# The last gather of a head on 96 partitions, its other 32 rows fetched by SyncE

**Profile.** How to read it: one execution, slowest core, us unless ns; L and a number is a source line. 1 busy time by engine, 2 the same in 40 slices (tenths; PEclk the granted TensorE clock), 3 DMA queues, 4 the chain that set the end, 5 groups by cost and what they waited for, 6 DMA issues and landing times.

```text
span 2696.3 us, 37227 instructions
## 1 busy us (share of the span) xinstructions
PE 1859.3 (69%) x9094; PEld 1408.7 (52%) x9094; DVE 2235.8 (83%) x8408; ACT 1251.4 (46%) x2708; POOL 1987.1 (74%) x2056
## 2 busy tenths in 40 slices
PE   7677887877778888888545565554555665675666
PEld 5455565655566666666433343443434444554554
DVE  5888888888888998889878888888878888888884
ACT  5455555555556665656533332333323334333333
POOL 3777777777777777777777777777777777777774
PEclk8667767776778878878767777777777788788778
DMA  3444444444443443433333333333333333333332
GB/s 92 121 116 119 120 117 120 119 118 120 117 117 111 116 117 113 115 100 102 105 104 107 106 107 104 106 105 104 106 106 107 104 104 107 104 105 104 106 104 66
DMA packets 135983, 292.62 MB, mean 109 GB/s; under 512 B 36848, under 2 KB 69232, under 8 KB 135408
## 3 DMA queue, kind: packets, MB, share of 16 engines
q0 software_dynamic: 98304, 268.57, 34.6%
q1 hardware_dynamic: 37200, 21.60, 2.8%
q10 hardware_dynamic: 288, 0.28, 0.0%
HBM read 289.25 MB, written 1.05 MB: 108 GB/s over the span
## 4 chain that ended last, share of the span: by engine, by line
POOL 38%; issue 25%; DMA 14%; PE 10%; DVE 9%; ACT 3%; POOLq 1%; PEldq 0%; DVEq 0%; ACTq 0%
POOL rows L375 38%; DMA rows<-kv,idx 14%; DVE acc L1155 3%; DVE p_s L1155 3%; PE p_c L832 2%; PE p_o L869 2%; PE p_x L791 1%; PE p_s L858 1%; ACT k_t L465 1%; ACT pt L459 1%; PE p_c L759 1%; DVE idx L1251 0%; DVE best L1189 0%; PE p_c L846 0%; PE p_s L825 0%
## 5 line engine op out<-in xcount | busy, mean ns | idle before, releaser
L375 POOL DMA_INDIRECT rows<-kv,idx x2048 | 1966.8, 960 | 657.5 <-issue 611.3
L1155 DVE SCALAR_TENSOR_TENSOR acc<-rows,wgt,acc 128x256 f32<-128x256 f32 x960 | 461.0, 480 | 149.4 <-DMA rows<-kv,idx 136.8
L1155 DVE SCALAR_TENSOR_TENSOR p_s<-rows,wgt,p_s 128x256 f32<-128x256 f32 x896 | 435.0, 485 | 172.1 <-DMA rows<-kv,idx 162.2
L791 PE MATMUL p_x<-cst,prob 128*128 128x128 f32 x1280 | 282.2, 382 | 383.4 <-DVE x L1301 234.7
L869 PE MATMUL p_o<-pt,v 128*128 128x128 f32 x2560 | 463.5, 348 | 24.7 <-ACT pt L459 24.7
L459 ACT ACTIVATE pt<-p_x 128x512 f32<-128x512 f32 x560 | 324.9, 598 | 290.0 <-PE p_x L791 288.1
L869 PEld LDWEIGHTS p_o<-pt,v 128*128 128x128 f32 x2560 | 426.1, 255 | 57.6 <-ACT pt L459 57.6
L791 PEld LDWEIGHTS p_x<-cst,prob 128*128 128x128 f32 x1280 | 225.9, 202 | 399.9 <-issue 380.1
L858 PE MATMUL p_s<-k_t,q_t 128*128 128x512 f32 x640 | 334.0, 655 | 20.9 <-ACT k_t L447 2.1
L832 PEld LDWEIGHTS p_c<-k_t,pt 128*128 128x128 f32 x1920 | 313.0, 248 | 60.1 <-ACT pt L459 53.1
L832 PE MATMUL p_c<-k_t,pt 128*128 128x32 f32 x1920 | 312.3, 320 | 32.9 <-ACT pt L459 32.7
(11 more groups left out here) (180 smaller groups left out, 2711.8 us busy)
## 6 DMA issues: line engine op xcount, KB each, us to landing
rows<-kv,idx POOLq DMA_INDIRECT x2048, 2.8
v<-adj SPq DMA_DIRECT2D x224, 64.0 KB
v<-adj SPq DMA_DIRECT2D x2, 1024.0 KB, 6.3
out<-x SPq DMA_DIRECT2D x16, 64.0 KB
x<-x SPq DMA_DIRECT2D x2, 384.0 KB, 4.6
rows<-wqpk SPq DMA_DIRECT2D x1, 512.0 KB, 10.7
rows<-keys SPq DMA_DIRECT2D x1, 512.0 KB, 12.4
wq_s<-wq SPq DMA_DIRECT2D x1, 512.0 KB, 12.2
```

The costliest lines, as they stand in the source:

```text
L375: nc.gpsimd.indirect_dma_start(out=rows[:, k, :], out_offset=None, in_=kv, in_offset=bass.IndirectOffsetOnAxis(ap=idx[:, h, k:k + 1], axis=0),
L791: last = nc.tensor.transpose(bank[:, i * P:(i + 1) * P], source[:, (4 * g + i) * P:(4 * g + i + 1) * P], ident)
L1155: ins = nc.vector.scalar_tensor_tensor(total if k == TOPK - 1 else part, rows[:, k, :], wgt[:, h, k:k + 1], part, ALU.mult, ALU.add)
```

**Old kernel.**

- median of 3 runs: 2698.86 us (2693.54 to 2702.29)
- the profiled execution's own time: 2698.11 us, span 2696.3 us
- VectorE (DVE) busy: 2235.8 us, 83%
- GpSimd (POOL) busy: 1987.1 us, 74%
- TensorE (PE) busy: 1859.3 us, 69%
- ScalarE (ACT) busy: 1251.4 us, 46%
- chain that ended last, by engine: POOL 38%, issue 25%, DMA 14%, PE 10%, DVE 9%
- mean granted TensorE clock: 0.77 of full speed

**Reference program.**

```python
kv_scores, indices = _pk(x, Wq_pk, pk_keys)               # (1, 2048, 8, 16): 16 picks of a head
ind = indices + offsets[None, None, :, None]              # head h: rows h * 2**14 ...
k = jnp.einsum('bnhk,bnhkd->bnhd', kv_scores, keys_table[ind])
v = jnp.einsum('bnhk,bnhkd->bnhd', kv_scores, values_table[ind])
sim = jnp.where(causal, jnp.einsum('bihd,bjhd->bhij', q, k), neg)
out = jnp.einsum('bhij,bjhd->bhid', jax.nn.softmax(sim, axis=-1), v)
```

**Change tried.** In tiles 8 to 15 the gather `k = 15` of each head takes partitions 0 to 95. For partitions 96 to 127 SyncE copies the 32 row numbers of the head from `idx` into one partition (`line`), reads them four at a time into registers, and issues one DMA of 1 KB for each row. The slot of `k = 15` then is slot 16 or 15 of `rows` by the parity of the head, so `rows` has 17 slots. `acc`, the buffer of head sums, goes from four sums to two in all tiles. GpSimd's loop over tiles becomes two.

```diff
-SUMS = 4
+SUMS = 2
+WHOLE = NT // 2
+ONES = 32
+LOADS = 4
-        rows = sb("rows", [P, TOPK, 2 * D])
+        rows = sb("rows", [P, TOPK + 1, 2 * D])
+        line = sb("line", [1, 2, ONES], U32)
...
+            def ones(t, h):
+                n, b = (t - WHOLE) * MH + h, h % 2
+                sp.wait_ge(idx_ready, nth(t, h))
+                if n:
+                    sp.wait_ge(row_free, nth(t, h - 2, RING_PARTS, RING_PARTS - 1) + RING_PARTS)
+                sp.dma_start(line[0:1, b, :], idx[P - ONES:P, h, TOPK - 1:TOPK]).then_inc(line_in[b], 16)
+                sp.wait_ge(line_in[b], 16 * (n // 2 + 1))
+                for low in range(0, ONES, LOADS):
+                    _, places = nc.values_load_multi_w_load_instructions(
+                        line[0:1, b, low:low + LOADS], engines=(mybir.EngineType.SP,), min_val=0,
+                        max_val=MH * NKEYS * NKEYS - 1,
+                        skip_runtime_bounds_check_because="a row of head h: h * 2**14 and a number below 2**14")
+                    for i in range(LOADS):
+                        p = P - ONES + low + i
+                        sp.dma_start(rows[p:p + 1, TOPK - b, :], kv[bass.ds(places[i], 1), :]).then_inc(ones_in[b], 16)
...
             def body(t, first, pieces, nxt):
+                if t >= WHOLE:
+                    for h in range(MH):
+                        ones(t, h)
+                        if h == 3:
+                            sp.wait_ge(res_ready, t)
+                            sp.dma_start(out_v[:, t - 1, :], x1[:, t - 1, :]).then_inc(out_done, 16)
+                    return
...
+                        short = not whole and k == TOPK - 1
+                        n, slot = (P - ONES, TOPK - h % 2) if short else (P, k)
                         nc.gpsimd.indirect_dma_start(
-                            out=rows[:, k, :], out_offset=None, in_=kv,
-                            in_offset=bass.IndirectOffsetOnAxis(ap=idx[:, h, k:k + 1], axis=0),
+                            out=rows[0:n, slot, :], out_offset=None, in_=kv,
+                            in_offset=bass.IndirectOffsetOnAxis(ap=idx[0:n, h, k:k + 1], axis=0),
                         ).then_inc(row_in[k], 16)
...
                 dve.wait_ge(row_in[k], nth(t, h) * 16)
+                slot = k
+                if k == TOPK - 1 and t >= WHOLE:
+                    dve.wait_ge(ones_in[h % 2], 16 * ONES * (((t - WHOLE) * MH + h) // 2 + 1))
+                    slot = TOPK - h % 2
```

More of the change, by code:

```diff
@@ L197, in build @@
         mask = [v_hi[:, 3 * N:3 * N + N // 2].bitcast(BF16), v_hi[:, 3 * N + N // 2:4 * N].bitcast(BF16)]
-        rows_flat = rows[:].rearrange("p k d -> p (k d)")
+        rows_flat = rows[:, 0:TOPK].rearrange("p k d -> p (k d)")
         wqpk_s = rows_flat[0:DKEY, 0:N]
@@ L238, in build @@
         row_in = [sem(f"row_in{k}") for k in range(TOPK)]
+        line_in = [sem(f"line_in{b}") for b in range(2)]
+        ones_in = [sem(f"ones_in{b}") for b in range(2)]
         adj_in = sem("adj_in")
@@ L365, in _, with gathers @@
             pool.wait_ge(wc_made, 4)
-            with pool.Fori(0, NT) as t:
+            def gathers(t, whole):
                 for h in range(MH):
@@ L374, in _ @@
                             pool.nop(nofuse=True)
+                        short = not whole and k == TOPK - 1
+                        n, slot = (P - ONES, TOPK - h % 2) if short else (P, k)
                         nc.gpsimd.indirect_dma_start(
-                            out=rows[:, k, :], out_offset=None, in_=kv,
-                            in_offset=bass.IndirectOffsetOnAxis(ap=idx[:, h, k:k + 1], axis=0),
+                            out=rows[0:n, slot, :], out_offset=None, in_=kv,
+                            in_offset=bass.IndirectOffsetOnAxis(ap=idx[0:n, h, k:k + 1], axis=0),
                         ).then_inc(row_in[k], 16)
+            with pool.Fori(0, WHOLE) as t:
+                gathers(t, True)
+            with pool.Fori(WHOLE, NT) as t:
+                gathers(t, False)
         @block.scalar
@@ L1154, in combine @@
                     dve.wait_ge(*done[0])
-                    ins = nc.vector.scalar_tensor_tensor(total if k == TOPK - 1 else part, rows[:, k, :],
+                    ins = nc.vector.scalar_tensor_tensor(total if k == TOPK - 1 else part, rows[:, slot, :],
                                                          wgt[:, h, k:k + 1], part, ALU.mult, ALU.add)
```

**Outcome.** Change in run time: +0.62%.

The changed kernel takes 2716.33 us (median of 6 runs, 2708.44 to 2725.33) against 2698.76 us of the kernel before (median of 6): 1.0062 of its time, 95% interval 1.0042 to 1.0082. The medians differ by 17.6 us. The profiled execution has a span of 2714.8 us, 18.5 us more than before.

A forecast was written before the change was run, and what follows sets the result against it. The prediction took GpSimd to set the pace before and SyncE's 22.5 us job after the change: 2.5 us over GpSimd's head in 64 heads, 160 us more, gives about 2860 us, range 2684 to 3180 us.

The forecast's parts named there:

- GpSimd sets the pace before: From tile 8 on: gathers every 1.25 us, 20.0 us a head of 16, 1280 us for the 64 heads.
- SyncE's job is 22.5 us: Per head in tiles 8 to 15: SyncE's serial row fetching takes 22.5 us against the 20 us it must fit in.
- the price of an issue: SyncE's row transfers: 0.33 us an issue, about 0.38 us with the gap, so 33 issues are 12.5 us a head.
- The copy: Row numbers copied into `line` must land before SyncE's reads: up to 2.8 us if it is like a gather.
- The term that no row priced: SyncE's eight groups a head, each four register reads with address arithmetic: estimated 0.9 us a group, 0.6 us to fit.
- VectorE's last step waits: In tiles 8 to 15: VectorE's last step waits for SyncE, and GpSimd stalls on the ring; 2.5 us a head.
- The excess times 64: Tiles 8 to 15: SyncE's 2.5 us over the head, in 64 heads, adds 160 us.
- the short gather: GpSimd, one gather in 16 with a quarter fewer rows: saves 15 us at most, about 10 us likely.
- the fixed part: Part of a gather's 0.95 us of work that does not go with its rows: likely some 0.3 us.
- The way to a faster kernel: Tiles 8 to 15: a group under 0.6 us hides SyncE and shorter gathers show, 2689 us; chance of faster 0.35.
- Two sums in place of four cost nothing: Buffer of head sums: a sum is stored 6 us after it is made, its buffer wanted a head later; no cost.

**Why the forecast had the direction and missed the size.**

**The main cause.** The change gives SyncE a serial job in each of the 64 heads of tiles 8 to 15: copy 32 row numbers, read them into registers, issue 32 transfers of one row. A job takes 20.45 us. GpSimd's gathers of the same heads took 20.13 us a head before. The 64 jobs run from 1376.6 us to 2685.5 us with hardly a wait but for their own copies, and set the end: 1308.8 us against GpSimd's 1288.6 us before are 20.3 us more, and SyncE starts 3.3 us earlier than GpSimd did. So its last row is issued 17.0 us after GpSimd's last gather ended before (2668.5 us), and these are 17.0 of the 18.5 us by which the span grew. Two experiments show it. With eight registers to a read in place of four, all transfers kept, the job is about 18.5 us and hidden, and the ratio to the kernel before is 1.0007 (0.9997 to 1.0016). With one gather a head taken from GpSimd in tiles 12 to 15 the changed kernel stayed at 2715.0 us, while the kernel before fell by 25 us.

**GpSimd sets the pace before, one gather each 1.25 us, 1280 us for the 64 heads.** Right on the engine and a little low on the time: the 64 heads took 1288.6 us, since some gathers take over 1.0 us, most of them in tiles 12 to 15. The kernel before gained 25 us when it had 32 gathers fewer.

**SyncE's job is 22.5 us, 2.5 us over GpSimd's head.** That the job exceeds the head and then sets the pace was right; this size is the step that failed. The term most in error is the price of an issue. It was taken from SyncE's loads of 128 rows, 0.33 us and 0.38 with a gap; the issue of one row took 0.225 us, 0.28 with the gap, so 32 of them are 9.1 us and not 12.2. The copy took 2.1 us from its issue to the first read, and not 3.2 (0.38 for its issue and 2.8 for its landing). The term that no row priced, 0.9 us for a read of four registers and the address arithmetic of four rows, was too small: the read took 0.59 us with its gap and the arithmetic 0.14 us a row, 1.15 us together, so 9.2 us a head and not 7.2. With 0.1 us to the next head these make up the 20.45 us measured. So 4.2 us too much and 2.0 us too little nearly offset each other, and over the 20.13 us of GpSimd's head 0.32 us is left in place of 2.5 us. Where the result hangs on a small difference of two large terms, an error of a tenth in one decides it. An excess of 0.32 us is much smaller than either error, so that the direction held is in part luck. The Trainium skill, page DMA: Bandwidth & Descriptors, section Latency and other measured facts, gives `tensor_load` a floor of about 600 ns. The trace is near that but goes below it: 0.557 us in the median for four registers, 0.457 us for the fastest read, 0.735 us for two registers and 0.781 us for eight.

**VectorE's last step waits, and GpSimd then stalls for a free slot.** The first half was right: the step that needs SyncE's rows stood still for 125 us in all, against 2 us before. The second was not: GpSimd never waited in tiles 8 to 15, and its gathers grew longer instead, by 14.8 us in tiles 12 to 15. It did wait where SyncE's job was far longer, 28.3 us with two registers to a read.

**The excess times 64.** This rule holds, less SyncE's head start, which the forecast did not subtract. With the measured job it is 0.32 us by 64, about 20.3 us, less 3.3 us, so 17.0 us. With two registers to a read the 64 jobs took 522.5 us more than GpSimd's heads before, less a head start of 6.7 us, and 512 us were measured. The head start also hides the loss at first: tiles 8 to 11 lost nothing.

**Up to 15 us, likely 10 us, from the short gather.** Wrong. Ninety-six rows took 0.915 us where 128 took 0.952 us. The gather's time hardly depends on its rows: the fixed part, for which the forecast assumed 0.3 us without a row that shows it, is about 0.8 us by these two points. The way to a faster kernel, 2689 us with SyncE hidden, therefore did not exist: with SyncE's rows left out the ratio was 1.0006 (0.9995 to 1.0017).

**Two sums in place of four cost nothing.** Right: tile 8 began at 1380.6 us against 1379.9 us, and the kernel with SyncE's rows left out, at the ratio 1.0006, kept the two sums.

**What to carry to other kernels.**

Before part of an engine's instruction is given to another engine, find out what that part is worth: here a quarter of the rows was 4% of the gather. Price an instruction from one of its own shape: the issue of one row took 0.225 us where that of 128 rows took 0.33. A helper that works item by item has to fit in the bottleneck's period; a job that exceeds it by 1.6% costs its excess in every round, less its head start. And a resource without a wait in the trace is not yet the limit: GpSimd never waited in tiles 12 to 15, yet less work for it brought nothing that can be measured.

**What the runs showed of the hardware.**

- An indirect gather of 1 KB rows cost GpSimd 0.952 us for 128 rows, 0.934 us for 112 and 0.915 us for 96 (means of the last gathers of the 64 heads; medians 0.946, 0.929 and 0.915).
- A register read of SBUF by SyncE took 0.735 us for two registers, 0.557 us for four and 0.781 us for eight. Why two cost more than four no run here shows.
- A DMA of one row with its address from a register took 0.225 us of SyncE's time, and 0.41 us from one row to the next with two register operations and gaps. A plain issue of 128 rows took 0.328 us.
- In the kernel before, more of GpSimd's gathers take over 1.0 us where VectorE's running sum lies in SBUF: 84 of 512 in tiles 4 to 7 and 30 of 512 in tiles 12 to 15, against 21 and 7 of 512 in tiles 0 to 3 and 8 to 11, with the sum in PSUM. In tiles 12 to 15 it became 109 in the changed kernel, and 96 of 480 in the kernel before with one gather of each head left out, where no row was late. With two registers to a read, where VectorE waited longest for late rows, it was 4 of 512. So late rows alone don't explain it. The Trainium skill, page SBUF — State Buffer, section Who interferes with whom, says that a VectorE instruction with two SBUF inputs contends with a GpSimd instruction that reads SBUF. The difference between the tiles of the kernel before fits that; no run here isolates it.
